# Identity matmuls in seven waits of TensorE in a four-stage network kernel

### What is the reference?

```python
x = L0_attn_x                                   # 4 x 1024 x 256, f32
x = _layernorm(x + _L0_attn_ref(x, ...))        # attention, 8 heads, sine of cosine scores
x = _layernorm(x + _L0_ffn_ref(x, ...))         # gate, up, silu, down; 768 wide, int weights
x = _layernorm(x + _L1_attn_ref(x, ...))        # convolution, gated scan, then a gelu FFN
x = _layernorm(x + _L1_ffn_ref(x, ...))         # top 2 of 8 experts, 512 wide
return x

def _L1_ffn_ref(x, router_w, router_b, W, V, W_out):
    ...
    top_vals, top_ids = jax.lax.top_k(router_logits, TOP_K)
    top_probs = jax.nn.softmax(top_vals, axis=-1)
    for e in range(N_EXPERTS):
        tok, slot = jnp.nonzero(top_ids == e, size=CAPACITY, fill_value=(N, 0))
        xin = x_pad[tok]
        a = xin @ W[e]
        b = xin @ V[e]
        y = a * (b * jax.nn.sigmoid(b)) @ W_out[e]
        out = out.at[tok].add(y * w)
```

### What was edited?

A helper `keep_busy` multiplies the 128x128 f32 identity with itself into a PSUM bank whose content nobody reads at that time. It is called in seven places: with 32 matmuls behind the meeting that ends the attention, with 55 ahead of the first `pre_pe_6`, with 30, 40 and 6 in the last batch of stage four, with 12 ahead of the last count, and with 110 between the wait for the last indices and the experts. Ahead of the 30, a wait for the VectorE step that reads the bank is added.

```diff
@@ -1958,7 +1958,11 @@
             exp_pe(PAIRS, own=False)
             meet(pe, 1)
 
-
+            def keep_busy(q, times):
+                for _ in range(times):
+                    pe.matmul(bank(q)[:, 0:P], ident, ident, start=True, stop=True)
+
+            keep_busy(7, 32)
             pe.sem_inc(pre_pe, 6)
             pe.sem_inc(ffn_pe, 7)
             pe.wait_ge(w3_in, W3_IN)
@@ -2083,6 +2087,7 @@
             pre_pe_5(0, 0)
+            keep_busy(7, 55)
             pre_pe_6(0, 0)
@@ -2210,6 +2215,9 @@
                 if not scan:
+
+                    pe.wait_ge(dve_a, now(15, b, 15))
+                    keep_busy(2, 30)
                     second_pe(i, r)
@@ -2230,7 +2238,11 @@
                 down_pe(i, r)
                 if scan:
                     mix_pe(*nxt)
+                if not scan:
+                    keep_busy(2, 40)
                 turn_pe(i, r)
+                if not scan:
+                    keep_busy(2, 6)
                 logits_pe(i, r)
@@ -2256,9 +2268,11 @@
             meet(pe, 2)
 
 
+            keep_busy(2, 12)
             count(B - 1)
             pe.sem_inc(pe6, 7)
             pe.wait_ge(idx6, 2 * B)
+            keep_busy(2, 110)
             for e in range(E):
                 r = e % 2
```

### What does the profiler show before the change?

One profiled execution on the slowest core, in us unless ns is written; L12 is line 12 of the kernel. 1 busy time (PEld: TensorE's weight loads), 2 busy tenths in 40 slices (PEclk: granted clock), 3 DMA queues, 4 the chain that ended last, 5 costly groups with the idle time before them and its releaser, 6 DMA issues.

```text
span 2146.3 us, 29999 instructions
## 1 busy us (share of the span) xinstructions
PE 1807.7 (84%) x8787; PEld 1053.1 (49%) x8787; DVE 1404.4 (65%) x2541; ACT 1115.5 (52%) x1621; POOL 337.9 (16%) x252
## 2 busy tenths in 40 slices
PE   7985999999999999997689999898889795638883
PEld 4652455554555545544455555555364554415551
DVE  4887998898998888884457766845465646211113
ACT  3556999999999999996111111132424141101113
POOL 0000000000000000000112111121314354322222
PEclk9996999999999999999699999999989897869997
DMA  4662222222222222232700210100011101124445
GB/s 107 177 179 75 66 71 68 74 68 68 66 66 67 66 66 67 66 98 64 215 20 11 59 49 10 49 10 10 20 40 35 65 18 57 49 75 99 102 104 168
DMA packets 157437, 152.62 MB, mean 71 GB/s; under 512 B 57095, under 2 KB 127615, under 8 KB 157380
## 3 DMA queue, kind: packets, MB, share of 16 engines
q1 hardware_dynamic: 146468, 134.91, 20.5%
q0 software_dynamic: 10240, 16.95, 3.6%
q10 hardware_dynamic: 672, 0.07, 0.0%
HBM read 97.58 MB, written 54.44 MB: 71 GB/s over the span
## 4 chain that ended last, share of the span: by engine, by line
PE 40%; issue 24%; DVE 16%; ACT 8%; POOL 7%; SPq 2%; DMA 2%; DVEq 1%; POOLq 0%; ACTq 0%
PE banks L1941 7%; PE banks L1886 6%; PE banks L2274 5%; DVE arena L1385 4%; PE banks L2106 3%; DVE arena L1401 3%; PE banks L1899 3%; ACT arena L966 3%; PE banks L2280 3%; POOL x_by_expert L748 2%; PE banks L1910 2%; PE banks L1921 1%; ACT arena L945 1%; PE banks L1820 1%; PE banks L2060 1%
## 5 line engine op out<-in xcount | busy, mean ns | idle before, releaser
L1385 DVE SCALAR_TENSOR_TENSOR arena<-arena,banks 128x1024 f32<-128x1024 f32 x256 | 309.4, 1219 | 52.1 <-ACT arena L966 51.5
L1401 DVE CUSTOM_DVE_ANT_0 arena<-arena,banks 128x1024 f32<-128x1024 f32 x256 | 306.1, 1218 | 26.3 <-PE banks L1941 10.6
L980 ACT ACTIVATE arena<-arena 128x1024 f32<-128x1024 f32 x256 | 291.8, 1144 | 18.7 <-DVE arena L1401 17.1
L1886 PE MATMUL banks<-arena 128*128 128x128 f32 x2048 | 274.0, 277 | 12.7 <-ACT arena L945 6.6
L1941 PE MATMUL banks<-arena 128*128 128x512 bf16 x1024 | 258.4, 383 | 22.3 <-DVE arena L1401 12.5
L966 ACT ACTIVATE arena<-banks 128x1024 f32<-128x1024 f32 x256 | 263.1, 1034 | 18.6 <-PE banks L1921 17.7
L1886 PEld LDWEIGHTS banks<-arena 128*128 128x128 f32 x2048 | 225.4, 141 | 91.6 <-issue 74.4
L2106 PE MATMUL banks<-arena 128*128 128x512 f32 x448 | 211.1, 633 | 17.5 <-ACT arena L1089 7.2
L945 ACT ACTIVATE arena<-banks 128x512 f32<-128x512 f32 x336 | 193.4, 605 | 9.6 <-PE banks L1886 9.6
L2050 PE MATMUL banks<-arena 128*128 128x512 f32 x384 | 174.3, 604 | 8.7 <-DVE arena L1526 6.4
L1941 PEld LDWEIGHTS banks<-arena 128*128 128x128 bf16 x1024 | 85.2, 99 | 170.0 <-DVE arena L1401 78.2
(11 more groups left out here) (229 smaller groups left out, 2542.7 us busy)
## 6 DMA issues: line engine op xcount, KB each, us to landing
arena<-in_L_attn_x SPq DMA_DIRECT2D x16, 512.0 KB, 5.0
arena<-q_planes SPq DMA_DIRECT2D x64, 128.0 KB
arena<-k_planes SPq DMA_DIRECT2D x64, 128.0 KB
q_planes<-arena SPq DMA_DIRECT2D x16, 384.0 KB, 3.0
k_planes<-arena SPq DMA_DIRECT2D x16, 384.0 KB, 4.5
arena<-fq_planes SPq DMA_DIRECT2D x128, 48.0 KB
arena<-q_planes SPq DMA_DIRECT2D x32, 192.0 KB
arena<-k_planes SPq DMA_DIRECT2D x32, 192.0 KB
```

The source lines that it names most:

```text
L980: act.activation(logits[:, u, :], logits[:, u, :], ACT.Exp, scale=-1.0, bias=nmax[:, u:u + 1], accum_out=rsum[:, u:u + 1]).then_inc(exp_ma ...
L1385: dve.scalar_tensor_tensor(out=logits[:, u, :], in0=sn[u % 2], scalar=10.0, in1=bank(2 * (u % 2), 2), op0=ALU.add, op1=ALU.mult).then_inc( ...
L1401: dve.tensor_tensor_reduce(out=logits[:, u, :], in0=logits[:, u, :], in1=bank(2 * (u % 2), 2), scale=1.0, scalar=3.0e38, op0=ALU.add, op1= ...
L1886: last = pe.transpose(bank(4 + part)[:, j * P:(j + 1) * P], logits[:, k, c:c + P], ident)
```

### How fast was the old version?

| what | value |
| --- | --- |
| profiled execution, time | 2147.8 us |
| span of the profile | 2146.3 us |
| mean granted TensorE clock | 0.933 |
| busy: TensorE, VectorE, ScalarE | 1807.7, 1404.4, 1115.5 us |
| chain that ended last: PE, issue, DVE | 40%, 24%, 16% |
| TensorE idle before L1968 (starts 1025.51 us) | 12.71 us |
| the engines' meeting over: first load issued behind it | 1016.98 us |
| TensorE idle before L2002 (starts 1079.53 us) | 15.04 us |
| TensorE idle before L2100 (starts 1809.21 us) | 8.49 us |
| TensorE idle before L2100 (starts 1863.87 us) | 10.73 us |
| TensorE idle before L2197 (starts 1869.52 us) | 1.97 us |
| TensorE idle before L2204 (starts 1879.18 us) | 3.95 us |
| last indices written by VectorE | near 1884.9 us |
| TensorE idle before L2002 (starts 1911.70 us) | 31.43 us |

### What did the forecast say?

The prediction took TensorE's half-clock work after idling, on the chain that ended last, as the cost to cut. Gains of 6, 1, 3 and 2 us sum to 12, taken as 11: 2137 us, range 2129 to 2146.

### Did it help?

The kernel needs nearly the same time, 0.35% less.

The changed kernel took 2139.2 us (median of 7 runs, 2135.13 to 2143.45) beside 2147.77 us before (7 runs). The ratio is 0.9965 with a 95% interval of 0.995 to 0.9981: 7.5 us faster, between 4.1 and 10.7. The ratios here are over all runs and not the quotients of the medians, from which they differ by up to 1.3 us. The profiled execution of the changed kernel took 2143.45 us, the slowest of its seven.

A forecast was written before the change was run, and what follows sets the result against it.

The forecast's parts named there:

- The main cause: Three places with bursts: TensorE, at half clock after standing still, is kept busy in idle time so real work starts warm.
- The price of one identity matmul: All bursts: one 128-column matmul is two records and should take 0.219 us warm; warming costs 2.0 us.
- the prediction's rival: All bursts: clock not raised, 0.44 us per matmul, overruns of 5.5, 9, 7, 21 us, about 2190 us; slower: 0.07.
- Head of stage three, 32 matmuls: After the attention: 9.0 us of matmuls in some 8.5; warm work gives back 8.5, taken as 6 us.
- sparse work behind the burst: Head of stage three: sparse work between may let the clock fall again, so 6 us was taken instead of 8.5.
- 55 matmuls: Ahead of the first `pre_pe_6`: they fill 12.0 of 15.04 us; gain put at 1 us.
- the fear that the rest of the wait cools the clock again: Behind the 55 matmuls: the unfilled rest of the 15.04 us may cool TensorE again, gain put at 1 us.
- The 30: Last batch: these matmuls help nothing, as the count behind them waits for VectorE.
- The 40 and the 6: Last batch: 40 take 8.8 of 10.73 us, L2100 gives back 1.8, logits with the 6 about 1.2: 3 us.
- The 110: Ahead of the experts: 24.1 + 2.0 of 26.8 us; L2274 gives 2.0, transposes 1, less possible overrun: 2 us.

### Why was the prediction right in its range and wrong in its terms?

The forecast was 2137 us, 11 us faster; measured were 2139.2 us, within the range of 2129 to 2146, and 7.5 us faster (4.1 to 10.7), so the gain was overestimated. The main cause is as argued: identity matmuls that last until the data come, or nearly so, leave TensorE at a granted clock of 1.00 where it was 0.50 to 0.56 in the first work behind the wait, and that work runs warm. The surest case is the experts. With only the 110 matmuls ahead of them kept, the granted clock in the first expert's transposes was 1.00 instead of 0.50, its up records (L2274 before) took 14.00 us instead of 15.96, it was 24.63 instead of 27.44 us from its transposes to the second expert's, and the kernel took 0.9989 of the time of the kernel before (0.998 to 0.9999). With all seven bursts but 55 instead of 110 there, TensorE idled 11.56 us after the burst, the transposes ran at a granted clock of 0.50 again, the up records took 15.45 us, and the ratio was 0.998 (0.9969 to 0.9991) instead of 0.9965, a difference that is not resolved in time. So by the traces neither the instructions nor their place make the gain, but the clock at the end of the wait. The transposes themselves took 1.97 us after those 11.56 us of idling and 1.04 in the changed kernel.

That the time fell into the range is in part luck. The largest term of the sum, 6 us for the 32 matmuls, gave nothing; the other six bursts, put at 6 us in all, gave 7.7 (a ratio of 0.9964, 0.995 to 0.9979, without the 32), and by the traces the parts of this were wrong too, the 55 put too low and the 40, 6 and 12 too high.

Point by point:

- *The price of one identity matmul*, 0.219 us warm, was near: 40 took 9.09 us at a granted clock of 1.00, 0.227 each. Cold it was 0.457, near the 0.44 of the prediction's rival, a slower kernel because identity matmuls do not raise the clock. They do: in the changed kernel the granted clock was 0.50 at the start of the bursts of 32, 30 and 110 and 1.00 at their end.
- *Head of stage three, 32 matmuls, forecast 6 us: nothing.* This is the largest miss. Kept alone they gave a ratio of 1.0005 (0.9996 to 1.0014), and without them the change kept its gain, 0.9964. Two steps failed. The burst was put at 9.0 us in a wait of 8.5; in the changed kernel's profile it took 10.10 us in 7.74 us (meeting over at 1019.13, weights there at 1026.87), and the transposes started 2.20 us late, more than the 1.77 us that their running warm gave back (1.91 instead of 3.68); with the 32 alone the burst took 9.41 us and they were 0.6 us late. And the clock did not stay up, where the prediction had counted 5.75 us for the two groups of 128x256 records behind (L2015 and L1981 before): between the transposes and the 128x256 records lie two waits for ScalarE, 2.08 and 1.11 us, and the two groups took 6.67 and 6.09 us, 6.77 and 6.19 before. With 22 matmuls first and 9 and 4 more in those waits they took 3.72 and 3.62 us, and the head of stage three (from the attention's last record to the end of the first qe projection) 42.76 us. Over all other profiles the head took 51.69, 46.68, 48.51, 46.72 and 46.84 us without the burst, 50.49, 46.13, 49.70 and 49.39 with it. The prediction named the danger, sparse work behind the burst, but took only 2.5 of 8.5 us off, the overrun included, instead of all.
- *55 matmuls, forecast 1 us: about 1.7 by the traces.* Kept alone they gave 0.9989 (0.9978 to 1.0001), 2.4 us, which does not exclude 1 or nothing. The transposes behind took 1.97 us in all six profiles with the burst, 3.38 to 3.68 without. From the start of the first qe projection to that of the next it took 48.1 to 48.3 us with it and 49.0 to 50.4 without, 1.7 us less on average. The step that failed is the fear that the rest of the wait cools the clock again: behind the burst 0.94 to 2.57 us of waiting were left, and the transposes still ran warm, at a granted clock of 1.00 in the profile with 2.57 us.
- *The 30, forecast nothing: perhaps 1 us.* It was argued that the count behind the transposes waits for VectorE, and it does, 8.2 to 8.5 us. But the last batch's up records behind that wait took 15.1 to 15.2 us in four of six profiles with the burst and 16.6 to 16.7 in two, against 16.6 to 16.7 in all four without, and the down records began sooner by as much. No run has the 30 alone, and with so few profiles this may be chance.
- *The 40 and the 6, forecast 3 us; with the 12, which got no term: little.* With the 30, 40, 6 and 12 alone the ratio was 0.9997 (0.9987 to 1.0007). The last transposes gave back their 1.7 us (1.97 instead of 3.68), but the logits were nearly warm in only two of six executions with the 40, 4.1 us, and took 5.5 us in the others. The 12 then ran cold (5.4 to 5.5 us) and in the changed kernel ended 2.1 us after VectorE had the choice of experts ready; without them the last count came 1.8 us sooner at equal logits. The step that failed is that the 12 got no term, as if they were hidden in the wait of 3.95 us ahead of the count. From the last batch's down records to the first expert the profiles with the 12 took 70.88 to 74.27 us, those without any of these bursts 72.54 to 72.72.
- *The 110, forecast 2 us: 2.4 in time.* The burst took 27.23 us of the changed kernel's wait, more than the 26.1 forecast, and the first transposes followed without a gap. From the issue of the load of the expert's rows to the transposes it was 4.20 us, and 3.80 to 3.86 in four profiles in which the load ended the wait after the burst, so here the burst overran by 0.3 to 0.4 us.

Not settled: the parts alone add up to 2.0 thousandths (0.5 more, then 1.1, 0.3 and 1.1 less), 4.3 us, against 7.5 of the whole. The intervals of the parts and of the whole are wide enough for that. Part of the difference has a trace: with the last batch's bursts alone the first expert's up records took 16.88 us, 15.96 before, and with the 110 they take 14.00. Whether more of it is interplay or measurement was not tried.

### What carries over to other kernels?

Where a row of the trace shows real work at half clock behind a known wait, and it is on the chain that ended last, filling the wait gives back that work's cold surcharge, here 1.7 to 2.8 us at the two places where it worked, and no more. The filling must last until shortly before the data come (with 0.94 to 2.57 us left the work behind ran warm, with 11.56 us cold), be reckoned partly at the cold price (0.457 instead of 0.227 us each here), and not stand ahead of something that can be ready sooner; and short waits right behind it can undo it, as the 2.08 and 1.11 us at the head did. Measure each place by itself: of seven bursts, by the traces, two (the 55 and the 110) carried most of the gain, the 32 at the head gave nothing, and the 12 delayed the count behind them by 1.8 us.

### What did the runs show of the hardware?

In these profiles the same code took different times from one execution to the next, mostly with the clock. The head of stage three (from the attention's last record to the end of the first qe projection) took 46.68 to 51.69 us in the five kernels without a burst in it, at a mean granted clock of 0.78 and 0.67 in these two, while the wait for its weights varied by 0.5 us; the second group of 128x256 records took 3.62 us in three of these profiles and 5.31 and 6.19 us in two. Within one profile, that of the kernel with only the 55, the same stretch of the pipelined chunks (between the qe projections of every second chunk) took 45.34 us at a granted clock of 1.00 and 47.00 us at 0.96. The profile of the changed kernel has 47.0 us twice where that of the kernel before has 45.3; as both values turn up in kernels with and without bursts ahead of that loop, these 3.4 us of its span are hardly the change's doing.

The clock fell here while TensorE was shown as busy nearly throughout. In the changed kernel it stood idle for only 0.63 and 0.44 us before and after 32 logit records of 8 columns, which took 4.15 us at a granted clock of 0.88, and the 12 identity matmuls right behind them ran at 0.51.
